# Sandwich block (causal attention and gated ternary MLP): the product that spreads a unit's maxima moved behind two maxima of the next unit

### What is the reference?

```python
x = x + layernorm(attention(layernorm(x)))      # T=2048 tokens, C=128, 16 heads of 8, causal, RoPE
x = x + layernorm(ffn(layernorm(x)))
# attention: softmax(q k^T / sqrt(8) + causal) v, then Wo
# ffn: h = silu(w1 x) * (w2 x); h = gelu(h1 h); h = gelu(h2 h); w3 h    (ternary weights with scales)
```

### Which lines change?

The list of maxima changes. In place of a unit's "neg" entry straight behind its own maxima, it comes behind the first two maxima of the unit that follows (`DELAY = 2`), for units 1 to 6. Unit 0 (whose entries are issued ahead of the scheduled part) and the last unit keep their places. The list sets both TensorE's order and which bank of the ring an entry takes. VectorE's order follows it. The weights W and the reduces' costs in the simulation differ as well (0.64 us plain and 0.84 us masked in place of 0.69 for both), so the orders of the whole attention stage are written anew.

```diff
+DELAY = 2
...
-W = (0.185, 0, 7.83, 8.635, 0.161, 5.907, 0, 0.156, 2, 0.959, 0.193)
+W = (0.138, 0, 6.069, 8.956, 0, 4.97, 0.5, 0.093, 1, 2.967, 0.103)
...
-    bank = 0.69
+    bank, masked = 0.64, 0.84
...
-    maxima = [e for u in range(len(ORDER)) for e in pieces(u) + [("neg", u)]]
+    maxima = list(pieces(0)) + [("neg", 0)]
+    for u in range(1, len(ORDER)):
+        behind = DELAY if u > 1 else 0
+        maxima += pieces(u)[:behind] + ([("neg", u - 1)] if u > 1 else []) + pieces(u)[behind:]
+    maxima.append(("neg", len(ORDER) - 1))
...
-            t["dve"] = max(t["dve"], t["pe"] + hop) + bank
+            t["dve"] = max(t["dve"], t["pe"] + hop) + (masked if e[2] == e[3] else bank)
```

### What does the profiler show before the change?

One profiled execution on the slowest core, in us unless ns is written; L12 is line 12 of the kernel. 1 busy time (PEld: TensorE's weight loads), 2 busy tenths in 40 slices (PEclk: granted clock), 3 DMA queues, 4 the chain that ended last, 5 costly groups with the idle time before them and its releaser, 6 DMA issues.

```text
span 137.1 us, 3684 instructions; the slowest of 8 cores (134.9 to 137.1 us)
## 1 busy us (share of the span) xinstructions
PE 127.2 (93%) x1412; PEld 87.1 (64%) x1412; DVE 92.9 (68%) x257; ACT 68.7 (50%) x122; POOL 64.6 (47%) x116
## 2 busy tenths in 40 slices
PE   5999999998899999899989989989999998999970
PEld 2344494467586654577667656757877654999960
DVE  0166996989692998998889799886861666633142
ACT  2164398827670700476178177438779400758230
POOL 8647736032157399995996980400455331000011
PEclk9999999999955999999999999999999999999998
DMA  3899991439377599600000000000000000000001
GB/s 76 162 276 173 247 258 39 83 52 283 65 136 153 103 298 179 120 0 5 0 7 0 5 0 0 5 0 5 0 5 5 0 0 0 5 0 0 0 0 41
DMA packets 5394, 9.54 MB, mean 70 GB/s; under 512 B 769, under 2 KB 2306, under 8 KB 5186
## 3 DMA queue, kind: packets, MB, share of 16 engines
q1 hardware_dynamic: 5378, 9.32, 30.1%
HBM read 6.83 MB, written 0.13 MB: 51 GB/s over the span
## 4 chain that ended last, share of the span: by engine, by line
PE 78%; DVE 9%; ACT 5%; issue 4%; POOL 2%; POOLq 1%; DVEq 0%; ACTq 0%
PE PS L567 16%; PE PS L659 14%; PE PS L585 14%; PE PS L740 8%; PE PS L635 8%; ACT PR L867 5%; PE PS L519 4%; PE PS L591 3%; DVE added L1129 3%; PE PS L732 2%; PE PS L548 2%; DVE Q L1041 1%; PE PS L510 1%; PE PS L596 1%; DVE K L1077 1%
## 5 line engine op out<-in xcount | busy, mean ns | idle before, releaser
L867 ACT ACTIVATE PR<-PS 128x1024 f32<-128x1024 f32 (+3 forms) x48 | 36.2, 813 | 22.9 <-PE PS L635 22.7
L585 PE MATMUL PS<-KP,QB 64*128 64x512 f32 x80 | 32.2, 494 | 0.7 <-DVE mpart L1129 0.4
L1132 DVE TENSOR_REDUCE mpart<-PS 128x1 f32<-128x512 f32 x48 | 30.2, 684 | 1.4 <-PE PS L585 1.2
L979 POOL TENSOR_SCALAR_AFFINE_SELECT PR<-PR 128x64 f32<-128x64 f32 x64 | 14.7, 258 | 28.3 <-ACT PR L867 28.2
L567 PE MATMUL PS<-warm 128*128 128x512 bf16 x88 | 26.1, 422 | 1.4 <-POOL warm L903 1.4
L1129 DVE CUSTOM_DVE_ANT_0 added<-PS,maskb 128x512 f32<-128x512 f32 x32 | 22.1, 691 | 4.5 <-DVE mpart L1132 0.2
L659 PE MATMUL PS<-PR,values 128*32 128x128 f32 (+7 forms) x768 | 22.4, 253 | 0.0
L635 PE MATMUL PS<-QB,KP 64*128 64x256 f32 (+3 forms) x192 | 21.0, 292 | 1.3 <-ACT PR L867 1.1
L659 PEld LDWEIGHTS PS<-PR,values 128*32 128x32 f32 x768 | 16.7, 113 | 5.6 <-issue 4.4
L585 PEld LDWEIGHTS PS<-KP,QB 64*128 64x128 f32 x80 | 13.1, 190 | 9.7 <-issue 3.4
L635 PEld LDWEIGHTS PS<-QB,KP 64*128 64x128 f32 x192 | 16.4, 191 | 4.0 <-ACT PR L867 3.5
(11 more groups left out here) (119 smaller groups left out, 182.0 us busy)
## 6 DMA issues: line engine op xcount, KB each, us to landing
h<-in_h SPq DMA_DIRECT2D x2, 1024.0 KB, 8.8
X<-in_x SPq DMA_DIRECT2D x4, 256.0 KB, 7.0
cos<-in_cos SPq DMA_DIRECT2D x4, 256.0 KB, 9.0
sin<-in_sin SPq DMA_DIRECT2D x4, 256.0 KB, 9.0
KP<-Khigh SPq DMA_DIRECT2D x8, 128.0 KB, 5.6
w<-in_w SPq DMA_DIRECT2D x1, 512.0 KB, 8.7
KP<-Khigh SPq DMA_DIRECT2D x8, 64.0 KB, 2.3
KP<-Klow SPq DMA_DIRECT2D x4, 128.0 KB, 5.9
```

Source lines behind the costliest of these rows:

```text
L585: last = nc.tensor.matmul(tile, queries, KP[rows, g, c * CH:(c + 1) * CH], start=True, stop=True)
L867: nc.scalar.activation(PR[:, s % PRING, :, :, :].rearrange("p m (k b) c -> p (m k) (b c)", k=KPS)[:, :, 0:width], PS[:, bank:bank + PAIRS_ ...
L979: nc.gpsimd.affine_select(out=edge, in_=edge, pattern=[[0, PAIRS_G], [0, PAIR], [CORES, STEP]], base=CORES - 1, channel_multiplier=-1, com ...
L1132: nc.vector.tensor_reduce(dst, tile, AX.X, ALU.max).then_inc(ring_used, 1)
```

### How long did it take before?

| what | value |
|---|---|
| median of 3 runs | 139.24 us (139.07 to 139.65) |
| the profiled execution's own time | 139.42 us |
| its span on the slowest core (core 5) | 137.1 us |
| spans of the 8 cores | 134.9 to 137.1 us |
| mean granted TensorE clock, the cores | 0.966 to 0.993 |
| busy: PE, DVE, ACT, POOL | 127.2, 92.9, 68.7, 64.6 us |
| chain that ended last, PE's share | 78% |

### What was predicted before the run?

It took VectorE to set the pace in mid-attention, idle at hand-overs: 4.1 us covered, less 1.0 us for TensorE's own work and 1.2 us for later scores, gives 1.9 us; forecast 137.3 us, range 135.9 to 139.3.

### Did it help?

Change in run time: +1.9%.

| what | before | after |
|---|---|---|
| median | 139.16 us (138.68 to 139.65, 4 runs) | 141.81 us (141.68 to 142.28, 4 runs) |
| ratio after / before | | 1.0194, 95% interval 1.0163 to 1.0225 |
| span of the slowest core, its mean granted clock | 137.1 us, 0.972 | 140.6 us, 0.903 |
| span of the fastest core, its mean granted clock | 134.9 us, 0.992 | 133.0 us, 0.999 |
| warm-up products (the line of `warm_up`) | 88 | 77 |

The change made the kernel 1.9% slower. The spans already say that this is not one effect: the slowest core lost 3.5 us, the fastest won 1.9 us. In the first batch of experiments the executions of the unchanged kernel spread from 139.25 to 149.57 us, with single cores or a whole die at a lower clock; that batch is therefore read by the spans and clocks of single cores, and not by its medians.

A forecast was written before the change was run, and what follows sets the result against it.

The forecast's parts named there:

- VectorE sets the pace: Middle of attention: whole units of 11.60 us hold 10.0 to 10.1 us of VectorE's work, with idle time at hand-overs.
- 1.4 us at unit 1: Wait ahead of unit 1's subtraction: two maxima of the next unit cover 1.4 of its 2.3 us.
- 0.5 us at each of three whole units: Hand-overs of three whole units: covering VectorE's idle time gives about 0.5 us at each.
- 1.2 us at two short ones: Hand-overs of the two short units: covering VectorE's idle time gives 1.2 us.
- 4.1 us in all: All covered hand-overs in attention: 4.1 us saved on VectorE, before what does not reach the end.
- 2.2 us of it do not reach the end: End of attention: of 4.1 us saved, 1.0 and 1.2 us are lost, leaving 1.9 us.
- 1.0 us to TensorE's own work: From 89.3 to 101.4 us TensorE is busy 11.75 of 12.1 us, so 1.0 us saved there is lost.
- 1.2 us to scores that start later: Scores start some 1.4 us later relative to the maxima, leaving more of unit 6 behind the last maximum: 1.2 us lost.
- The terms then add up to the kernel's time: Whole kernel: 4.1 - 1.0 - 1.2 = 1.9 us gained, giving 137.3 us; the shared tail is untouched.
- part of TensorE's is filler: Whole units: TensorE's 11.2 us of work include filler, such as a pair of warm-up products at each hand-over.
- The strongest way to the other side: Six hand-overs: held-back scores starve ScalarE and TensorE, 0.3 us lost at each, 141.0 us; slower by over 0.5%: 0.13.
- The new constants only widen the range: Whole attention stage: costs of 0.64 us plain and 0.84 us masked reorder it, which widens the range; no size given.

### Why was the prediction wrong?

The prediction was 137.3 us, 1.9 us faster than before; measured were 141.81 us, 2.65 us slower. **The main cause of the outcome is TensorE's granted clock.** In the changed order it falls from 2.4 to 1.2 GHz on five of eight cores around 50.5 to 53.5 us and on a sixth at 35 us, for 27.3 us, and the metric is the slowest core. With twelve warm-up products (matmuls whose result nobody uses) added to the changed order, so that the clock held in most cores, it took 136.79 us, 1.7% less than the kernel before. With four warm-up products taken from the unchanged order, all eight cores fell at 51.0 to 53.5 us in the profiled execution, which took 142.65 us, with no product held back in it.

Point by point:

- *VectorE sets the pace, and each hand-over from one unit to the next leaves it idle: covering that gives 1.4 us at unit 1, 0.5 us at each of three whole units and 1.2 us at two short ones, 4.1 us in all.* That the product can run under the next unit's reduces is right, and the total was met, by luck. On a core with full clock the time from the first subtraction of a unit's maxima to the last fell from 64.05 to 59.98 us, 4.07 us, but VectorE's idle time in it only from 9.7 to 7.7 us. Much of the rest is work put off: the new weights move the normalisations of finished units out of the hand-overs, three of six behind the last subtraction. The parts are off as well: the idle time fell by 0.5 us up to unit 2's subtraction (2.5 to 2.0 us), by 1.1 us in the three whole units (4.5 to 3.4 us) and by 0.4 us in the two short ones (2.7 to 2.3 us). The 1.4 us of unit 1 came out of a wait of 2.3 us that the page of the slowest core shows inside its stretch at half clock; at full clock this wait was 0.82 us. The last unit's wait grew from 0.24 to 1.31 us.
- *2.2 us of it do not reach the end (1.0 us to TensorE's own work, 1.2 us to scores that start later), 1.9 us do.* The number was met at full clock: from the first subtraction to the start of the last weighted sum it is 69.6 us before (36.2 to 105.8), 67.7 us after (35.7 to 103.4). The span of that core fell from 135.5 to 133.0 us, half a microsecond of which was there before attention began (the cores of the kernel before differ by 1.0 us in that). The argument is not borne out, as it was made for the delay: with the delay alone and the weights of before, the last subtraction came 2.5 us sooner and the last weighted sum no sooner at all (69.7 us). How the 2.2 us split was not measured.
- *The terms then add up to the kernel's time.* This step failed. The sum took "part of TensorE's is filler" as free room and had no term for TensorE's clock, so it put at nothing what a new placing of that filler does to it; the runs showed about 4 us for 10.2 us at half clock and 7.6 us for 27.3 us. The page of before showed two slices at half clock and cores at 0.966 to 0.993, with spans of 136.4 to 137.1 us for the slow ones and 134.9 to 135.5 us for the others: one stretch of 6.8 us at half clock was already some 1.5 us of the metric. A change that rewrites TensorE's order can move that term, and it moved it by more than the whole gain. Between the unchanged kernel's fastest and the changed kernel's slowest core lie 5.7 us, and the changed kernel's own cores differ by 7.6 us with one program.
- *The strongest way to the other side: scores held back, filler grows, turns are missed, 141.0 us.* The time was near, the mechanism was not. Filler went down, from 88 to 77 warm-up products, where this rival has it grow. The total is not what decides, though: the new weights without the delay had 95 and took 142.62 us. Where the products stand does: with four added to the changed order among unit 2's maxima no core fell anew around 51 us, with four taken from the unchanged order there all eight fell. At full clock the changed kernel loses nothing at the hand-overs.
- *The new constants only widen the range.* Wrong. At full clock the kernel before has spans of 134.9 to 135.5 us. The new constants alone give 136.9 us, the delay alone 135.3 to 136.0 us, both together 133.0 us. So the gain belongs to neither half but to both together.

How the fall costs time: in the kernel before, a weighted sum of 48 matmuls took 1.12 us on core 0 at full clock and 1.99 us on core 5 at half clock. TensorE is then busy without a pause and VectorE waits for it. Cores with 10.2 us at half clock ended about 4 us later than cores with none (unchanged order less four products, against the unchanged one); the changed kernel's core with 27.3 us ended 7.6 us later than its core with none.

The Trainium skill, in "TensorE: Matmul & The Clock Gate", section "Part 1: The HAM clock gate (the "warmup" mystery)", says that the throttled state is the default and that activity releases it. The runs agree in direction: in the profiled executions, four products fewer and all eight cores fell, twelve more and none had a stretch of over 3.4 us before the last 10 us. One core of the changed kernel, recorded busy without a pause from 51.0 to 62.5 us, stayed at the half level all that time.

What stays open: why cores with one program differ, and why the early stretch, which begins at 35 to 41 us, ended after 6.8 us on each of the five cores of the kernel before that had it, and lasted 27.3 us on one core of the changed order, and 13.7 to 27.3 us on three of its cores when four products were added behind it. The changed order has less filler there (one warm-up product ahead of unit 1's product in place of two), but no run varied that alone. Nor do the runs tell which of the twelve products are needed, and with all twelve one execution in four still took 143.80 us.

### What carries over to other kernels?

Read the granted clock of every core before a sum is made, and treat warm-up products in thin stretches as load-bearing: a reorder that moves or removes them needs a term for the clock. When one program gives cores that differ by several per cent, plot span against clock first; the core at full clock shows what the change does, the slowest one what the clock takes. Check also at which clock a wait was read before it becomes a term of a sum. If the fastest core improves and the slowest gets worse, try a few more filler products where TensorE waits anyway before judging the order. Weights tuned for one order are part of it, and each half alone can be worse than both.

### What did the runs show of the hardware?

- TensorE's clock fell with the engine recorded almost without idle time: in the changed kernel, core 0, its only recorded gap between 47.9 us and the end of the fall's first matmul was 0.20 us. What ran were maxima on 64 of 128 rows at VectorE's pace with one 512-column bf16 product in 1.2 us. Its recorded busy time did not tell this core from one that kept its clock: from 48 to 51 us it was 2.80 us on core 0, which fell, and 2.79 us on core 7, which did not. The Trainium skill's section "HAM oscillation — how this bites in real kernels", in "TensorE: Matmul & The Clock Gate", tells of falls behind long idle gaps between matmuls; ahead of this fall the records show no such gap, and the measurement decides for this case.
- A full TensorE did not bring the clock back at once: core 5 of the changed kernel was recorded busy 11.50 of 11.50 us from 51.0 to 62.5 us and stayed at the half level to about 62.7 us.
- In the profiles of all eight kernels the granted clock is either 1.0 or 0.5 of full speed; other values in the window view, as 0.59 from 51 to 54 us in the unchanged order with four products fewer, are windows that span a change.
- Eight cores with one program fell in different places and for 0 to 27.3 us in one execution, so the slowest of eight can show the bad case every time: the slowest cores of the changed kernel's four executions lie at 140.0 to 140.6 us, and their times within 0.6 us of each other.
